# Routing 6250 graph nodes to eight experts: four token buffers, unequal chunks, and the other half of the first normalisation on VectorE

## The chip, the core and the metric

The kernel runs on one core of one Trainium2 chip. The metric is the device time of one execution in microseconds (us). Lower is better.

## What is computed

The program is one layer of a graph network. `x` holds 6250 nodes of 256 features. The nodes are normalised, go through three rounds of graph attention over 206,250 edges (8 heads of 32 features) and, beside that, through a linear attention. The sum is the residual `x`. The last part is a mixture of experts with 8 experts, of which each node takes two:

```
xn = _layernorm(x)
x  = x + gnn(xn, src, dst) + mix(xn)

t      = _layernorm(x)                       # the tokens
probs  = softmax(t @ router_w.T)             # 8 experts
rw, re = top_k(probs, 2);  rw = rw / sum(rw)
out    = x + t + sum over the two picks of rw * (gelu(t @ w1[e] + b1[e]) @ w2[e] + b2[e])
```

## The kernel before, in words

The 6250 nodes are padded to 49 tiles of 128 rows. The program is a row of blocks, and all engines meet at the end of each one: `prologue`, three times `edge_pass` (with `next_nodes` between them), and then `route`, `experts` and `combine`, which share the buffers made in `feed_forward`. Inside a block every engine runs its own written order, and only semaphores tie the engines together. `wait_ge(sem, k)` stops an engine until `sem` has reached `k`; `need` is the same and leaves the wait out when `k` is zero.

**`prologue` (lines 154 to 524)** does two things at once. It normalises `x` and multiplies it by the first weights, in 7 chunks of 7 tiles, and VectorE meanwhile makes tables of the edges (`last`, `path`, `group_idx`, `loc`, `key`, `prev`, `flag`, `follow`). Per chunk, `stats(n)` on VectorE gives mean and variance, `root(n)` on ScalarE the square root, `inverse(n)` on VectorE the reciprocal. The normalising itself is split by the parity of the chunk: for even `n` VectorE makes a `shift` and ScalarE's `norm(n)` writes the seven tiles; for odd `n` VectorE writes them itself, in `inverse(n)`. TensorE then transposes (`turn`) and multiplies (`multiply`), two tiles (a lot) at a time, and ScalarE copies both results out of PSUM (`copy_xt`, `copy_rows`). The order on ScalarE is fixed: `root(n + 1)` stands ahead of the copies of chunk `n`, and `norm(n + 1)` stands behind the second lot of chunk `n` where `n + 1` is even. The order on VectorE is fixed too: `stats(0)`, the table work up to `group_idx`, `inverse(0)`, more table work, `stats(1)`, `inverse(1)`, `stats(2)`, `stats(3)`, `inverse(2)`, and only then the tables that need the gathered edges (line 311 on), with the remaining `stats` and `inverse` strewn between them. `inverse(5)` stands behind the work on `prev`, which is read back from memory.

**`route` (lines 1432 to 1762)** takes the 49 tiles in 7 chunks of 7. For chunk `n`:

- SyncE loads the residual into one of three buffers `xin`.
- VectorE's `normalise(n)` divides the sums of the graph attention (`graph`), adds them (line 1564) and makes the statistics; `inverse(n)` follows ScalarE's `root(n)`.
- ScalarE's `norm(n)` writes the tokens into `tok[:, n % 2]`, one of two buffers.
- TensorE transposes the tokens (`turn`), ScalarE copies them out, and TensorE multiplies them by the router (`score`).
- VectorE subtracts the largest logit (`logits`), adds tokens and residual (`rest`, line 1583), and after ScalarE's `Exp` finds the two best experts (`picks`).
- TensorE counts how many tokens picked each expert (`rank_picks`), and VectorE turns the counts into row numbers, `slot_i` (`places`).
- GpSimd (POOL in the profile) scatters the tokens to their experts' rows in `slots_d`: per tile two indirect DMAs of 128 rows of 258 words, 98 in all, each counted in `scattered[n % 2]`.

On VectorE step `n` runs `normalise(n)`, `places(n - 2)`, `inverse(n)`, `logits(n - 1)`, `rest(n - 1)`, `picks(n - 1)`. On ScalarE it runs `root(n)`, `norm(n)`, the `Exp` of chunk `n - 1`, and the copies of chunk `n`. A token buffer is written again only when the scatters that read it have landed:

```
def norm(n):
    act.wait_ge(inv_ready, n + 1)
    need(act, T.scattered[n % 2], 16 * 2 * G * (n // 2))
```

The same wait stands in `picks` and `places`. `experts` starts when all 98 scatters have landed.

Of the kernel before, what the change touches and what calls it, by code (L numbers as in the profile page):

```python
# [12 lines left out]
P = 128  # L13
# [52 lines left out]
CHUNK_TILES = 7  # L66
UNIT, UNIT_BITS = 256, 8
# [86 lines left out]
def prologue(nc, T, x, src_t, W, al, ar, dst_last, dst_groups):  # L154
# [3 lines left out]
    with ExitStack() as ctx:  # L158
# [6 lines left out]
        def ps(name):  # L165
# [49 lines left out]
        w_loaded, stat, var_ready, rooted, inv_ready, normed, normed_odd, turned, xt_out, row_done, row_out, er_out = map(sem, (  # L215
            "w_loaded", "stat", "var", "rooted", "inv", "normed", "normed_odd", "turned", "xt_out", "row", "row_out", "er_out"))
# [14 lines left out]
        with nc.Block() as block:  # L231
            @block.vector
            def _(dve):
# [23 lines left out]
                def inverse(n):  # L257
# [3 lines left out]
                    if n % 2 == 0:  # L261
                        dve.scalar_tensor_tensor(shift[:, one], mv[:, one, 0], -1.0, inv[:, one], ALU.mult, ALU.mult
                                                 ).then_inc(inv_ready, 1)
                    else:
# [4 lines left out]
                        s.then_inc(normed_odd, 1)  # L269
# [4 lines left out]
                stats(0)  # L274

# [12 lines left out]
                inverse(0)  # L288
# [129 lines left out]
            def _(act):  # L418
# [43 lines left out]
                norm(0)  # L462
                for n in range(CHUNKS):
                    if n + 1 < CHUNKS:
                        root(n + 1)
                    for k in range(LOTS):
# [5 lines left out]
                        if k == 1 and n + 1 < CHUNKS and n % 2 == 1:  # L472
# [959 lines left out]
def route(nc, T, router_t, w1, b1, w2, b2):  # L1432
# [3 lines left out]
    with ExitStack() as ctx:  # L1436
# [8 lines left out]

        G = CHUNK_TILES
        CHUNKS = NT // G
        LOTS = -(-G // 2)
        wide = [P, G, EXPERTS]
        ones = sb("ones", [P, P])  # L1450
# [6 lines left out]
        tok = sb("tok", [P, 2, G, XROW])  # L1457
# [40 lines left out]
        with nc.Block() as block:  # L1498
            @block.sync
            def _(sp):  # L1500
                sp.dma_start(rt_sb[:, :, :], router_t.rearrange("(c p) n -> p c n", p=P)).then_inc(loaded, 16)
                for n in range(CHUNKS):
                    need(sp, based, n - IN + 1)
                    sp.dma_start(xin[:, n % IN, :, :], T.base_d[n * G * P:(n + 1) * G * P, :]
                                 .rearrange("(t p) f -> p t f", p=P)).then_inc(x_in[n % IN], 16)
                    if n == 1:
# [8 lines left out]
            def _(pool):  # L1515
# [13 lines left out]
                pool.memset(resets[:, :, 0:1], 0.0).then_inc(ready, 1)  # L1529
                pool.memset(resets[:, :, 1:G], 1.0).then_inc(ready, 1)  # L1530
                pool.wait_ge(T.blanked, 16 * 2 * NG)
                for n in range(CHUNKS):
                    pool.wait_ge(slots_ready, n + 1)
                    for t in range(G):
                        for i in range(2):
                            pool.indirect_dma_start(  # L1536
                                T.slots_d, bass.IndirectOffsetOnAxis(ap=slot_i[:, n % 2, i, t:t + 1].bitcast(U32),
                                                                     axis=0),
                                tok[:, n % 2, t, :], None).then_inc(T.scattered[n % 2], 16)
                for u in range(2):  # L1540
                    pool.wait_ge(T.scattered[u], 16 * 2 * G * slot_total(CHUNKS, u, 2))

            @block.vector
            def _(dve):
# [8 lines left out]

                def normalise(n):

                    chunk = T.acc[:, n * G * ROW:(n + 1) * G * ROW]
                    w = heads_of(chunk, HD + 1)
                    y = xin[:, n % IN, :, :]
                    link(dve.tensor_scalar(den[:, :].unsqueeze(2), w[:, :, HD:HD + 1], 1e-30, None, ALU.max))
                    link(dve.reciprocal(den[:, :], den[:, :]))  # L1560
                    link(dve.tensor_tensor(graph[:, :, :].rearrange("p t (h k) -> p (t h) k", k=HD), w[:, :, 0:HD],
                                           den[:, :].unsqueeze(2).to_broadcast([P, G * HEADS, HD]), ALU.mult))
                    dve.wait_ge(x_in[n % IN], (n // IN + 1) * 16)
                    link(dve.tensor_tensor(y, y, graph[:, :, :], ALU.add))
                    for t in range(G):
                        link(dve.bn_stats(st[:, t, :], y[:, t, :]), wait=t == G - 1)
                    for t in range(G):
                        link(dve.bn_aggr(mv[:, t, :], st[:, t, :]), wait=t == G - 1)
                    need(dve, rooted, n)
                    dve.tensor_scalar(sd[:, :].unsqueeze(2), mv[:, :, 1:2], EPS, None, ALU.add  # L1570
                                      ).then_inc(var_ready, 1)

                def inverse(n):
                    dve.wait_ge(rooted, n + 1)
                    link(dve.reciprocal(inv[:, n % 2, :], inv[:, n % 2, :]))
                    dve.scalar_tensor_tensor(shift[:, n % 2, :], mv[:, :, 0], -1.0, inv[:, n % 2, :], ALU.mult,
                                             ALU.mult).then_inc(inv_ready, 1)

                def rest(n):

                    chunk = T.acc[:, n * G * ROW:(n + 1) * G * ROW]
                    dve.wait_ge(tok_ready, n + 1)
                    dve.tensor_tensor(chunk.rearrange("p (t r) -> p t r", r=ROW)[:, :, 0:FEAT], xin[:, n % IN, :, :],
                                      tok[:, n % 2, :, 0:FEAT], ALU.add).then_inc(based, 1)

                def logits(n):

                    dve.wait_ge(lg_done, n + 1)
                    by_tile = lg_ps[:, 0:G * EXPERTS].rearrange("p (t e) -> p t e", e=EXPERTS)
                    link(dve.tensor_reduce(red[:, :].unsqueeze(2), by_tile, AX.X, ALU.max))  # L1590
# [500 lines left out]
```

## Time and profile before

| what | value |
| --- | --- |
| three runs, median (lowest to highest) | 7079.74 us (7077.76 to 7083.6) |
| the profiled execution: its time | 7070.03 us |
| the profiled execution: its span, first to last instruction | 7068.3 us |
| prologue, first instruction to the first gather of the edges | 0 to 108.2 us |
| route, from the meeting before it to its last scatter's end | 6471.9 to 6754.8 us |

A time in the rows below is a start, in us from the first instruction of the span; the number behind it is a duration. What stands in square brackets is how long the engine had been idle and what ended that.

### The profile page before, as it was taken

The numbers are of one execution on the slowest core, as the hardware profiler recorded it, in microseconds if no ns is written. First come the engines' busy times: TensorE is split into PE (matmuls) and PEld (weight loads), VectorE is DVE, ScalarE is ACT, GpSimd is POOL, SyncE is SP. The second block draws the span as 40 slices with busy tenths as digits, with TensorE's granted clock in tenths as the row PEclk, the third lists the DMA queues.
The fourth block names the chain that finished last, engine by engine and source line by source line (L and its number), as shares of the span: only waits on it lengthen the run. The fifth ranks groups of instructions, "written<-read, shape, count | busy, mean of one in ns | idle before, by whom it ended". The sixth has DMA issues, their size and how long they took to land. (4 is left out here: it accounts for less than half of the span.)

```text
span 7068.3 us, 125714 instructions
## 1 busy us (share of the span) xinstructions
PE 4895.8 (69%) x22524; PEld 3545.5 (50%) x22525; DVE 4958.6 (70%) x11873; ACT 3580.3 (51%) x9084; POOL 4863.0 (69%) x5105
## 2 busy tenths in 40 slices
PE   5777777777766777777777766667677776665265
PEld 3555555555444555555555545455445554444264
DVE  6777777777775777777777776677767677776434
ACT  5555555555544555555555544444444444443222
POOL 4777777777773777777777773777777777774342
PEclk8787777887887777778777878788878788877587
DMA  7555555555553555555555553555555555544135
GB/s 213 159 160 160 155 159 157 159 155 160 159 156 112 158 157 160 159 157 158 160 159 155 157 159 114 150 151 151 150 148 153 151 152 150 149 141 133 53 113 184
DMA packets 613016, 1068.08 MB, mean 151 GB/s; under 512 B 201754, under 2 KB 402694, under 8 KB 612618
## 3 DMA queue, kind: packets, MB, share of 16 engines
q0 software_dynamic: 246464, 697.34, 36.2%
q1 hardware_dynamic: 315290, 320.19, 14.7%
q10 hardware_dynamic: 50992, 48.10, 2.1%
q14 instruction: 241, 1.97, 0.1%
q8 instruction: 29, 0.48, 0.0%
HBM read 935.93 MB, written 129.10 MB: 151 GB/s over the span
## 5 line engine op out<-in xcount | busy, mean ns | idle before, releaser
L602 POOL DMA_INDIRECT g_rows<-rows_d,idx x4848 | 4609.1, 951 | 1560.0 <-issue 1444.5
L1109 PE MATMUL sum_ps<-weighted,hot 128*128 128x264 f32 x10848 | 3579.1, 479 | 6.7 <-DVE weighted L826 3.6
L1109 PEld LDWEIGHTS sum_ps<-weighted,hot 128*128 128x128 f32 x10848 | 2401.0, 237 | 486.9 <-issue 89.5
L958 ACT ACTIVATE square<-row,neg_loc 128x128 f32<-128x128 f32 x5424 | 1722.3, 388 | 151.9 <-ACT hot L961 25.0
L826 DVE TENSOR_TENSOR weighted<-g_rows,ex_ps 128x1024 f32<-128x1024 f32 x1356 | 1619.6, 1215 | 169.1 <-ACT ex_ps L974 168.6
L1072 PE MATMUL turn_ps<-ident,e 128*128 128x128 f32 x339 | 133.8, 395 | 1506.9 <-DVE e L760 1506.9
L961 ACT ACTIVATE hot<-square,one 128x512 f32<-128x512 f32 x1356 | 978.9, 722 | 150.8
L967 ACT ACTIVATE resc<-ex_ps 128x8 f32<-128x8 f32 x339 | 60.3, 178 | 1666.2 <-PE ex_ps L1092 1666.2
L1072 PEld LDWEIGHTS turn_ps<-ident,e 128*128 128x128 f32 x339 | 55.1, 163 | 1682.4 <-issue 996.8
L844 DVE TENSOR_TENSOR acc<-acc,sum_ps 128x264 f32 x1356 | 574.3, 423 | 333.9 <-issue 277.4
L754 DVE TENSOR_TENSOR pre<-g_rows,er_ps 128x32 f32<-128x32 f32 x1356 | 207.5, 205 | 542.2 <-POOLq L586 308.3
L974 ACT ACTIVATE ex_ps<-below_m 128x128 f32<-128x128 f32 x339 | 95.3, 281 | 799.8 <-DVE below_m L817 799.8
L736 DVE TENSOR_SCALAR hot_t<-loc_row,col 128x2176 bf16<-128x2176 bf16 x339 | 450.0, 1327 | 0.0
L1063 PEld LDWEIGHTS er_ps<-er,hot_t 128*128 128x128 bf16 x5424 | 199.7, 100 | 110.7 <-issue 73.4
L766 DVE TENSOR_TENSOR_SCAN er_ps<-flags,turn_ps 128x128 f32<-128x128 f32 x339 | 146.0, 431 | 138.9 <-PE turn_ps L1072 138.9
L1063 PE MATMUL er_ps<-er,hot_t 128*128 x5424 | 194.6, 176 | 50.8 <-DVE hot_t L736 50.3
L1536 POOL DMA_INDIRECT slots_d<-k_tok,k_slot_i x98 | 101.8, 1039 | 179.9 <-DVE k_slot_i L1645 151.8
L817 DVE TENSOR_TENSOR below_m<-e,turn_ps 128x128 f32<-128x128 f32 x339 | 97.1, 286 | 175.9 <-PE turn_ps L1098 174.9
L1098 PE MATMUL turn_ps<-ident,bwd 128*128 128x128 f32 x339 | 121.0, 357 | 128.7 <-DVE bwd L811 128.5
L1935 POOL DMA_INDIRECT homes_d<-x_y,x_home_i x112 | 108.8, 971 | 131.6 <-issue 105.2
L742 DVE TENSOR_REDUCE er_ps<-er_ps 128x128 f32<-128x384 f32 x339 | 189.0, 558 | 2.9 <-PE er_ps L1063 2.9
L834 DVE TENSOR_TENSOR acc<-acc,resc 128x264 f32 x339 | 147.7, 436 | 61.6 <-DVE acc L844 37.0
(272 smaller groups left out, 5461.8 us busy)
## 6 DMA issues: line engine op xcount, KB each, us to landing
loc_row<-loc_d SPq DMA_DIRECT2D x339, 512.0 KB
g_rows<-rows_d,idx POOLq DMA_INDIRECT x4848
slots_d<-blank SPq DMA_DIRECT2D x226, 258.0 KB
flags<-flag_d SPq DMA_DIRECT2D x2712, 8.1 KB
m_xt<-xt_d ACTq DMA_DIRECT2D x147, 128.0 KB
x_slots<-slots_d SPq DMA_DIRECT2D x56, 258.0 KB, 2.8
rows_d<-g_rows SPq DMA_DIRECT2D x14, 924.0 KB, 4.2
c_y<-homes_d SPq DMA_DIRECT2D x14, 896.0 KB, 11.8
```

The source lines that it names most:

```text
L602: pool.indirect_dma_start(S.rows[:, at, :], None, T.rows_d[l], bass.IndirectOffsetOnAxis(ap=T.idx[:, u, k * LOT + j:k * LOT + j + 1].bitca ...
L736: dve.tensor_scalar(S.hot_t[:, :, 0:P], S.loc_row[:, u, :], T.col[:, 0:1], None, ALU.is_equal).then_inc(S.hot_t_ready, 1)
L742: dve.tensor_reduce(S.fwd.rearrange("p (t h) -> p t h", h=HEADS).unsqueeze(3), S.er_ps[:, 0:GT * 3 * HEADS].rearrange("p (t k h) -> p t h ...
L754: dve.tensor_tensor(S.pre[:, one].rearrange("p (t h) -> p t h", h=HEADS), el[:, :, :, HD], S.fwd[:, one].rearrange("p (t h) -> p t h", h=H ...
L826: dve.tensor_tensor(out[:, :, 0:HD], raw[:, :, 0:HD], S.ex[:, v * m:(v + 1) * m].unsqueeze(2).to_broadcast([P, m, HD]), ALU.mult).then_inc ...
L834: dve.tensor_tensor(heads_of(w, HD + 1), heads_of(w, HD + 1), S.resc.unsqueeze(2).to_broadcast([P, HEADS, HD + 1]), ALU.mult).then_inc(S.s ...
L844: dve.tensor_tensor(w, w, S.sum_ps[v % SUMS][:, 0:ROW], ALU.add).then_inc(S.added, 1)
L958: nc.scalar.activation(S.square[:, j, :], T.row[:, :], ACT.Square, bias=at).then_inc(S.squared, 1)
L961: nc.scalar.activation(S.hot[:, u, 4 * q:4 * q + 4, :], S.square[:, :, :], ACT.Relu, scale=-1.0, bias=T.one[:, 0:1]).then_inc(S.squares_re ...
L1063: i = nc.tensor.matmul(S.er_ps[:, t * 3 * HEADS:(t + 1) * 3 * HEADS], S.hot_t[:, t, 0:P], T.er3_flat[:, bass.ds(d[t // BT] * 3 * HEADS, 3 ...
L1072: nc.tensor.transpose(S.e_t, S.e[:, :], T.ident[:, :]).then_inc(S.e_t_ready, 1)
L1109: i = nc.tensor.matmul(S.sum_ps[v % SUMS][:, 0:ROW], S.hot[:, u, t, :], S.weighted[:, u, t, :], start=(t % BT == 0), stop=(t % BT == BT - 1))
```

## The change

Two places are edited.

In `prologue` the parity of the normalising is turned round: VectorE writes the even chunks (0, 2, 4, 6) and ScalarE the odd ones (1, 3, 5). `inverse(0)`, which now holds the seven normalising instructions of chunk 0, moves from behind `group_idx` to right behind `stats(0)`. ScalarE's `norm(0)` ahead of the loop is gone, and `norm(n + 1)` stands in the loop where `n` is even.

In `route` the chunks have sizes 2, 5, 7, 7, 7, 7, 7, 7 (eight of them), and there are four token buffers and four sets of `slot_i` in place of two. A token buffer thus waits for the scatters of chunk `n - 4`. The scatters still count in two semaphores, by parity, so GpSimd itself now waits, ahead of the scatters of chunk `n`, until those of chunk `n - 2` have landed (`sent(n - 2)`). The weights of the experts are loaded behind the load of the third chunk, not the second. The instructions on a chunk of `g` tiles are the old ones on `g` tiles.

```diff
+ROUTE_SIZES = (2, 5, 7, 7, 7, 7, 7, 7)
...
                     link(dve.reciprocal(inv[:, one], inv[:, one]))
-                    if n % 2 == 0:
+                    if n % 2 == 1:
                         dve.scalar_tensor_tensor(shift[:, one], mv[:, one, 0], -1.0, inv[:, one], ALU.mult, ALU.mult
                                                  ).then_inc(inv_ready, 1)
                     else:
...
-                        s.then_inc(normed_odd, 1)
+                        s.then_inc(normed_even, 1)
...
                 stats(0)
+                inverse(0)
...
                 link(dve.tensor_copy(group_idx[:, :], group_of[:, :]), "group_idx")
-                inverse(0)
...
-                    pe.wait_ge(normed_odd if n % 2 else normed, n // 2 + 1)
+                    pe.wait_ge(normed if n % 2 else normed_even, n // 2 + 1)
...
                 root(0)
-                norm(0)
...
-                        if k == 1 and n + 1 < CHUNKS and n % 2 == 1:
+                        if k == 1 and n + 1 < CHUNKS and n % 2 == 0:
                             norm(n + 1)
...
-        G = CHUNK_TILES
-        CHUNKS = NT // G
-        LOTS = -(-G // 2)
+        SIZES = ROUTE_SIZES
+        CHUNKS = len(SIZES)
+        G = max(SIZES)
+        FIRST = [sum(SIZES[:n]) for n in range(CHUNKS + 1)]
+        LOTS = [-(-g // 2) for g in SIZES]
+        SLOTS_TOK = 4
...
+        def sent(n):
+
+            return 16 * 2 * sum(SIZES[m] for m in range(n % 2, n + 1, 2)) if n >= 0 else 0
...
-        tok = sb("tok", [P, 2, G, XROW])
+        tok = sb("tok", [P, SLOTS_TOK, G, XROW])
...
-        slot_i = sb("slot_i", [P, 2, 2, G], I32)
+        slot_i = sb("slot_i", [P, SLOTS_TOK, 2, G], I32)
...
-                    if n == 1:
+                    if n == 2:
                         for to, w in ((T.w1_sb, w1), (T.w2_sb, w2)):
...
                     pool.wait_ge(slots_ready, n + 1)
-                    for t in range(G):
+                    need(pool, T.scattered[n % 2], sent(n - 2))
+                    for t in range(SIZES[n]):
...
-                    need(dve, T.scattered[u], 16 * 2 * G * (n // 2))
+                    need(dve, T.scattered[n % 2], sent(n - SLOTS_TOK))
...
-                    need(dve, T.scattered[n % 2], 16 * 2 * G * (n // 2))
-                    dve.tensor_copy(slot_i[:, n % 2, :, :], slot[:, :, :]).then_inc(slots_ready, 1)
+                    need(dve, T.scattered[n % 2], sent(n - SLOTS_TOK))
+                    dve.tensor_copy(slot_i[:, n % SLOTS_TOK, :, 0:g], slot[:, :, 0:g]).then_inc(slots_ready, 1)
...
                     act.wait_ge(inv_ready, n + 1)
-                    need(act, T.scattered[n % 2], 16 * 2 * G * (n // 2))
-                    for t in range(G):
-                        a = nc.scalar.activation(tok[:, n % 2, t, 0:FEAT], xin[:, n % IN, t, :], ACT.Identity,
+                    need(act, T.scattered[n % 2], sent(n - SLOTS_TOK))
+                    for t in range(SIZES[n]):
+                        a = nc.scalar.activation(tok[:, n % SLOTS_TOK, t, 0:FEAT], xin[:, n % IN, t, :], ACT.Identity,
```

## Rows read from the trace of the kernel before

**Rows 1.** Stages: window, its us, busy us (instructions) per engine, clock, DMA share, GB/s.

```profile
0.00:108.00 108.00, 63.49 (x310) 51.55 (x311) 65.56 (x202) 51.76 (x118) 20.37 (x37) 0.97 0.81 233
6558.00:6755.00 197.00, 43.45 (x188) 39.38 (x188) 71.92 (x254) 32.86 (x59) 85.91 (x84) 0.50 0.19 65
```

**Rows 2.** Instruction groups of route: busy us, mean ns, idle before and its releasers.

```profile
L1536 POOL DMA_INDIRECT slots_d<-k_tok,k_slot_i x98 | 101.8, 1039 | 179.9 <-DVE k_slot_i L1645 151.8 <-issue 28.0
...
L1702 ACT ACTIVATE k_tok<-k_x,k_shift,k_inv 128x256 f32<-128x256 f32 x49 | 24.8, 588 | 115.5 <-DMA slots_d<-k_tok,k_slot_i 114.6 <-DVE k_shift L1576 0.9
```

**Rows 3.** Timeline of POOL in route: scatters of chunks 0, 1 and the last two.

```profile
6515.87 2.63 POOL L1536 DMA_INDIRECT slots_d<-k_tok,k_slot_i  x1 [42.75 <-DVE k_slot_i L1645]
...
6557.40 0.96 POOL L1536 DMA_INDIRECT slots_d<-k_tok,k_slot_i  x1 [22.31 <-DVE k_slot_i L1645]
6558.67 1.91 POOL L1536 DMA_INDIRECT slots_d<-k_tok,k_slot_i  x1 [0.30 <-issue]
6560.89 0.97 POOL L1536 DMA_INDIRECT slots_d<-k_tok,k_slot_i  x1 [0.30 <-issue]
...
6719.42 1.63 POOL L1536 DMA_INDIRECT slots_d<-k_tok,k_slot_i  x1 [0.30 <-issue]
...
6753.79 0.97 POOL L1536 DMA_INDIRECT slots_d<-k_tok,k_slot_i  x1 [0.30 <-issue]
```

**Rows 4.** Timeline of VectorE in route: one step, from picks to rest.

```profile
6541.85 0.21 DVE L1600 TENSOR_REDUCE k_red<-k_prob 128x7 f32<-128x56 f32 x1 [24.25 <-ACT k_prob L1712]
...
6546.62 0.21 DVE L1559 TENSOR_SCALAR k_den<-acc 128x56 f32<-128x56 f32 x1
...
6547.40 2.02 DVE L1561 TENSOR_TENSOR k_graph<-acc,k_den 128x1792 f32<-128x1792 f32 x1
...
6554.63 0.21 DVE L1632 COPY k_total<-k_place_ps 128x56 f32<-128x56 f32 x1
...
6557.27 0.17 DVE L1576 SCALAR_TENSOR_TENSOR k_shift<-k_mv,k_inv 128x7 f32<-128x7 f32 x1
...
6557.73 2.01 DVE L1583 TENSOR_TENSOR acc<-k_x,k_tok 128x1792 f32<-128x1792 f32 x1
```

**Rows 5.** Timeline of ScalarE in the same step: the tokens are written.

```profile
6536.71 3.55 ACT L1702 ACTIVATE k_tok<-k_x,k_shift,k_inv 128x256 f32<-128x256 f32 x7 [23.89 <-DMA slots_d<-k_tok,k_slot_i]
```

**Rows 6.** Timelines of ScalarE and VectorE at the end of route and the start of experts.

```profile
6700.46 3.55 ACT L1702 ACTIVATE k_tok<-k_x,k_shift,k_inv 128x256 f32<-128x256 f32 x7 [22.70 <-DMA slots_d<-k_tok,k_slot_i]
...
6715.36 0.22 DVE L1632 COPY k_total<-k_place_ps 128x56 f32<-128x56 f32 x1 [5.01 <-PE k_place_ps L1752]
...
6765.81 0.43 DVE L1907 COPY x_w_now<-f_w 128x512 f32 x1 [32.31 <-PEq L1498]
```

**Rows 7.** Timeline of VectorE in route: the add of chunk 0 and of chunk 2.

```profile
6477.71 2.02 DVE L1564 TENSOR_TENSOR k_x<-k_x,k_graph 128x1792 f32<-128x1792 f32 x1 [1.54 <-DMA k_x<-base_d]
...
6507.32 2.02 DVE L1564 TENSOR_TENSOR k_x<-k_x,k_graph 128x1792 f32<-128x1792 f32 x1
```

**Rows 8.** Timeline of VectorE in the prologue: chunk 1 normalised, inverse(2), tables.

```profile
29.68 2.35 DVE L267 TENSOR_SCALAR xs<-xs,mv,inv 128x256 f32<-128x256 f32 x7
...
38.73 0.20 DVE L260 RECIPROCAL inv<-inv 128x7 f32<-128x7 f32 x1 [0.49 <-ACT inv L426]
...
41.39 2.05 DVE L311 TENSOR_SCALAR loc<-dst_v,win_base 128x512 f32<-128x512 int32 x4 [2.26 <-DMA dst_v<-in_dst_groups,group_idx]
...
70.59 2.29 DVE L326 TENSOR_TENSOR prev<-key,prev 128x2048 f32<-128x2048 f32 x1 [5.56 <-DMA prev<-key_d]
```

**Rows 9.** Timeline of ScalarE in the prologue: norm(0), roots of chunks 1, 4 and 6.

```profile
22.82 3.55 ACT L432 ACTIVATE xs<-xs,shift,inv 128x256 f32<-128x256 f32 x7 [5.08 <-DVE shift L262]
29.20 0.21 ACT L426 ACTIVATE inv<-sd 128x7 f32<-128x7 f32 x1 [2.84 <-DVE sd L254]
...
60.31 0.21 ACT L426 ACTIVATE inv<-sd 128x7 f32<-128x7 f32 x1 [2.09 <-DVE sd L254]
...
79.91 0.21 ACT L426 ACTIVATE inv<-sd 128x7 f32<-128x7 f32 x1 [1.85 <-DVE sd L254]
```

More of the change, by code:

```diff
@@ L66 @@
 CHUNK_TILES = 7
+ROUTE_SIZES = (2, 5, 7, 7, 7, 7, 7, 7)
+assert sum(ROUTE_SIZES) == NT
 UNIT, UNIT_BITS = 256, 8
@@ L1561, in normalise @@
-                    link(dve.tensor_tensor(graph[:, :, :].rearrange("p t (h k) -> p (t h) k", k=HD), w[:, :, 0:HD],
-                                           den[:, :].unsqueeze(2).to_broadcast([P, G * HEADS, HD]), ALU.mult))
-                    dve.wait_ge(x_in[n % IN], (n // IN + 1) * 16)
-                    link(dve.tensor_tensor(y, y, graph[:, :, :], ALU.add))
-                    for t in range(G):
-                        link(dve.bn_stats(st[:, t, :], y[:, t, :]), wait=t == G - 1)
-                    for t in range(G):
-                        link(dve.bn_aggr(mv[:, t, :], st[:, t, :]), wait=t == G - 1)
+                    g = SIZES[n]
@@ L1569, in normalise @@
+                    dve.wait_ge(x_in[n % IN], (n // IN + 1) * 16)
+                    link(dve.tensor_tensor(y, y, graph[:, 0:g, :], ALU.add))
+                    for t in range(g):
+                        link(dve.bn_stats(st[:, t, :], y[:, t, :]), wait=t == g - 1)
+                    for t in range(g):
+                        link(dve.bn_aggr(mv[:, t, :], st[:, t, :]), wait=t == g - 1)
                     need(dve, rooted, n)
-                    dve.tensor_scalar(sd[:, :].unsqueeze(2), mv[:, :, 1:2], EPS, None, ALU.add
+                    dve.tensor_scalar(sd[:, 0:g].unsqueeze(2), mv[:, 0:g, 1:2], EPS, None, ALU.add
@@ L1579, in rest @@
+                    dve.scalar_tensor_tensor(shift[:, n % 2, 0:g], mv[:, 0:g, 0], -1.0, one, ALU.mult, ALU.mult
+                                             ).then_inc(inv_ready, 1)
                 def rest(n):
-                    chunk = T.acc[:, n * G * ROW:(n + 1) * G * ROW]
+                    g = SIZES[n]
                     dve.wait_ge(tok_ready, n + 1)
-                    dve.tensor_tensor(chunk.rearrange("p (t r) -> p t r", r=ROW)[:, :, 0:FEAT], xin[:, n % IN, :, :],
-                                      tok[:, n % 2, :, 0:FEAT], ALU.add).then_inc(based, 1)
+                    dve.tensor_tensor(chunk_of(n).rearrange("p (t r) -> p t r", r=ROW)[:, :, 0:FEAT],
+                                      xin[:, n % IN, 0:g, :], tok[:, n % SLOTS_TOK, 0:g, 0:FEAT], ALU.add
+                                      ).then_inc(based, 1)
@@ L1618, in picks @@
                                       ).then_inc(picks_ready, 1)
-                    need(dve, T.scattered[u], 16 * 2 * G * (n // 2))
-                    link(dve.tensor_copy(tok[:, u, :, FEAT], token[:, n * G:(n + 1) * G]), wait=False)
-                    link(dve.tensor_copy(tok[:, u, :, FEAT + 1], lowest[0][:, :]), wait=False)
-                    link(dve.tensor_tensor(red[:, :], top[0][:, :], top[1][:, :], ALU.add))
-                    link(dve.tensor_scalar(red[:, :], red[:, :], 1e-12, None, ALU.max))
@@ L1624, in picks @@
[L1624 to L1626 removed]
+                    need(dve, T.scattered[n % 2], sent(n - SLOTS_TOK))
+                    link(dve.tensor_copy(tok[:, u, 0:g, FEAT], token[:, FIRST[n]:FIRST[n + 1]]), wait=False)
+                    link(dve.tensor_copy(tok[:, u, 0:g, FEAT + 1], lowest[0][:, 0:g]), wait=False)
@@ L1790, in experts @@
         x_in = T.x_in
-        routed = [16 * slot_total(NT // CHUNK_TILES, u, 3) if u < 3 else 0 for u in range(IN)]
+        routed = [16 * slot_total(len(ROUTE_SIZES), u, 3) if u < 3 else 0 for u in range(IN)]
         sent = T.sent
```

158 lines of the change are left out of this document (88 added, 70 removed).

## The prediction

> **What bounds the kernel now.** I read first the busy time by stage. In the prologue all engines have work at once and none is full [rows 1]. In route, between 6558 and 6755, VectorE is busy for 72 of 197 us, ScalarE for 33, POOL for 86 [rows 1]. No engine is the bound there; something waits in a ring. The groups of route tell which: POOL sat idle for 152 us until VectorE had made `slot_i`, and ScalarE for 115 us, before it writes tokens, until scatters had landed [rows 2]. Each waits for the other, by way of two token buffers.
>
> The timelines show one turn of that ring. The scatters of chunk 0 run from 6515.87 to 6535.09 (the start of chunk 1 less its idle time) [rows 3]. They land, and only then, at 6536.71, ScalarE writes the tokens of chunk 2 [rows 5]. VectorE, idle for 24.25 us, gets its `Exp` at 6541.85, does `picks`, the next `normalise` and `places` [rows 4], and POOL starts chunk 1 at 6557.40, 22.31 us after it stopped [rows 3]. A turn is 6557.40 - 6515.87 = 41.5 us: about 18 of scatters, 1.6 of landing, 21 of the three other engines. Scatters of one chunk never run beside the work on the next but one.
>
> The prologue is another kind of chain. ScalarE waits for VectorE's statistics at the root of chunk 1 (2.84 us), of chunk 4 (2.09) and of chunk 6 (1.85) [rows 9], and VectorE waits for the gathered edges and for `prev` [rows 8]. All edge passes start behind it, so what it loses or gains moves the end one for one.
>
> **Route: four buffers.** `norm(n)` now waits for chunk n - 4. What runs then without that wait? One step of VectorE, from rows 4 and 5: `normalise` 6546.62 to 6554.63, 8.01 us; `places` and `inverse` to the end of `shift`, 6557.44, 2.81; ScalarE starts the tokens some 0.03 later, and from there to the start of `picks` were 6541.85 - 6536.71 = 5.14; `picks` 6546.62 - 6541.85 = 4.77. The sum is 20.76 us. `logits` and `rest` fit into the 5.14. Rest follows `shift` by 0.46 us [rows 4], so the logits weren't waited for; they came from tokens begun 20.7 us earlier [rows 5], and the new step leaves as much.
>
> POOL needs 14 x (0.97 + 0.30) = 17.8 us for a chunk where nothing disturbs it [rows 3]. Now VectorE works beside it. The one place where they met is line 1583: its 2.01 us lie over the second scatter of chunk 1, which took 1.91 in place of 0.97, and in the last chunk but one 1.63 [rows 3, 4]. So such an instruction costs POOL 0.94 or 0.66. In a new step two more of the same length, lines 1561 and 1564 [rows 4, 7], fall on scatters. Three at 0.94 are 2.8, and a chunk is 20.6 us on POOL against 20.76 on VectorE. The unseen price has bounds: nothing, and the whole instruction, 3 x 2.02 = 6.1, as POOL can't be held longer than VectorE works. I take 0.94, the row of an instruction of the same kind and size, and 1.5 us in all for those that follow each other closely.
>
> The Trainium skill (SBUF — State Buffer, Who interferes with whom) says that a VectorE instruction with two inputs in SBUF contends with GpSimd's reads, and in the same section that `tensor_tensor` was not seen to stall a DMA; by the second alone the end would come some 4 us earlier than mine, but the trace's 1.91 us disagrees with it.
>
> **Route: the small first chunks.** Before, the add of chunk 0 began at 6477.71, when its load had landed [rows 7], and the first scatter at 6515.87 [rows 3]. With two tiles I estimate, from the durations of rows 4 and 5 scaled by tiles: load landed by 6475.8 (not later than 6477.71; not before 6474.5, when `graph` is done), statistics 6477.5, inverse 6478.2; `normalise(1)` with five tiles 5.85, so 6484.05; inverse, tokens, `Exp` and the start of `picks(0)` at 6489.0, its end at 6493.1. Step 2: 8.01 to 6501.1, `places(0)` 2.2, and the first scatter's start-up some 1.0: **6504.3**, 11.6 us earlier. `picks(1)` starts at 6493.1 + 8.01 + 2.6 + 5.14 = 6508.8 and ends at 6513.3. From there steps of 20.76: step 4 starts at 6534.1, and chunk 2's scatters at 6534.1 + 8.01 + 2.34 + 0.45 = 6544.9. Chunks 0 and 1, with 4 and 10 scatters, leave POOL idle; that costs nothing, since VectorE sets the pace.
>
> **Route: the end.** Chunk 5 starts at 6544.9 + 3 x 20.76 = 6607.2. Only `rest` meets it: 17.8 + 0.9, to 6625.9. Chunk 6 is ready when TensorE has counted: before, 6715.36 - 6700.46 = 14.9 us after ScalarE's tokens of the last chunk, and the scatter 2.8 later [rows 6]; now 6607.2 + 17.7 = 6624.9, so it follows without a gap, 18.8 with one `rest`, to 6644.7. Chunk 7 takes 17.8: 6662.5. With the 1.5 above, **6664**. The old end was 6753.79 + 0.97 = 6754.8 [rows 3], and experts began 11 us later [rows 6]; that stays. **Route gains 91 us.** Chunk sizes by themselves would give nothing without the buffers, apart from the 11.6.
>
> **What I cost at nothing.** POOL's wait for chunk n - 2: landing takes 6536.71 - 6535.09 = 1.6 us [rows 3, 5], and the scatters of chunk n - 1, 5 us at the least, lie between; without that cover it would be 1.6 x 6, about 10 us. Behind it on POOL are only scatters. SyncE's weights go behind the third load, so chunk 3's load takes the place that chunk 2's had; that one was in time for the add at 6507.32 [rows 7], and the new one is wanted at some 6516. Eight chunks in place of seven are one more step; its small instructions are counted above.
>
> **Prologue: parity.** VectorE's seven instructions are 2.35 us [rows 8], ScalarE's 3.55 [rows 9]. Chunk 0 is normalised at about 20.4 and not at 22.82 + 3.55 = 26.4 [rows 9]. But ScalarE runs `root(1)` ahead of the copies of chunk 0, and `stats(1)` stands behind the tables on VectorE. These are now 2.35 + 0.5 later for `inverse(0)`, less 0.4 for the old one: root and copies go from 29.20 to 31.7, **+2.5**. TensorE's early start ends at that wait.
>
> Next, `norm(1)` lies inside chunk 0 and delays its later copies and `root(2)`; `inverse(2)`, at 38.73 before [rows 8], comes at some 43.5, and writes seven tiles for 2.35 more, so that line 311 starts at 46.0 and not at 41.39. That is 4.7 us on the tables, `prev` goes from 70.59 to 75.2 [rows 8], and `inverse(5)`, behind two instructions of 3.6 us on it, to 79. Now it is ScalarE that needs it, in the middle of chunk 4, about 74.4 by my count of the copies (8.2 us a chunk, 3.1 more where a norm is in it): it waits **4.8**, with TensorE behind it. `norm(3)` waits **0.9** for the later `inverse(3)`. What goes is the 2.09 and 1.85 at the roots [rows 9], since VectorE is ahead of ScalarE there. Both orders have three norms in the loop. Sum: 2.5 + 0.9 + 4.8 - 3.9 = 4.3; I take **+4.5**, between 0 (no wait at `inverse(5)`) and +8 (the old waits stay too).
>
> **Sum.** -91 + 4.5 = -86.5. The profiled execution took 7070.0 (span 7068.3 and 1.7 around it), so 6983.5. The three runs lie 9.7 above it at the median, 7079.74; I predict for such runs 7079.74 - 86.5 = **6993**.
>
> **Rivals.**
> *POOL becomes the bound.* If each of the three long instructions holds POOL for its whole 2.02 us, a chunk takes 23.9 from chunk 2 on: 6544.9 + 3 x 23.9 + 19.8 + 19.8 + 17.8 = 6674, a time of 7003; if all of VectorE's some 18 us a step slow it at 0.94 in 2.01, a chunk is 26.2 and the time about 7012. For it: 1.91. Against it: scatters ran at 0.97 beside the short instructions of `picks` [rows 3]. The lock for a whole instruction is what the Trainium skill's section named above states; in part the trace agrees, with 0.94 of 2.01.
> *A step is longer than 20.76*, by a wait that the old ring hid, say 3 us in each of six: 7011.
> *The prologue gains:* if chunk 0's six us carried through, 7079.74 - 91 - 6 = 6983. Against it: `root(1)`.
> *Slower.* Scatters come in a nearly unbroken stream. If each then cost what the very first cost, 2.63 + 0.30 [rows 3], route would end at 6504.3 + 98 x 2.93 = 6791, and the time be 7121. It decides from 2.5 us a scatter on. Against it: from 6719.42 to 6753.79 are 26 intervals without a gap, 1.32 us each [rows 3].
> *No change:* ScalarE's wait is only moved to POOL. Against it: the landing is covered, as shown.
>
> **Numbers.** Forecast 0.65 (its own range 6985 to 7001), POOL the bound 0.17, longer step 0.07, prologue gains 0.07, slower 0.03, no change 0.01. A range from 6981 to 7014 holds all but the last two and the edges. About 0.2% can be told from no change here; so faster 0.96, same 0.01, slower 0.03.
>
> **What would show it.** First scatter 9 to 14 us earlier after the start of route; starts of chunks 2 to 5 some 21 us apart; no idle time before ScalarE's tokens that ends with a DMA; second scatters near 1.9 us, and more of these; line 311 near 46 and the first gather of edges at about 113, not 108. A prologue shorter than before, chunks 24 us or more apart, or POOL waiting for scatters, would prove me wrong.

## The result, and the profile after

The changed kernel takes 6992.3 us, median of four runs (6989.31 to 6994.72), beside 7080.23 us (7077.76 to 7083.6) for the kernel before: a ratio of 0.9875, 95% interval 0.9858 to 0.9892. The profiled execution took 6994.72 us, its span 6993.0 us.

The two profiled executions, cut at the same four marks:

| stage | before, us | after, us | difference |
| --- | --- | --- | --- |
| start to the first gather of the edges | 108.2 | 112.7 | +4.5 |
| first gather to the start of route (three edge passes) | 6363.7 | 6374.8 | +11.1 |
| route: its start to the end of the last scatter | 282.9 | 192.0 | -90.9 |
| of it: start to the first scatter | 44.0 | 31.9 | -12.1 |
| after the last scatter: experts and combine | 313.5 | 313.5 | 0.0 |

Nothing was changed in the edge passes. They took 6363.6 us in a second execution of the old kernel and 6365.2 in a second one of the new, and 6363.6 to 6368.4 in all other executions, so the +11.1 is this execution's. The gain is made in route. Its size depends on the execution too: the old route took 282.9, 283.1 and 278.6 us in three executions, the new one 191.6 to 192.0 in four, so it is worth 87 to 91 us.

The groups of route, as in [rows 2]:

```profile
L1549 POOL DMA_INDIRECT slots_d<-k_tok,k_slot_i x98 | 112.3, 1146 | 78.3 <-DVE k_slot_i L1674 50.3 <-issue 28.0
L1732 ACT ACTIVATE k_tok<-k_x,k_shift,k_inv 128x256 f32<-128x256 f32 x49 | 25.0, 588 | 15.6 <-DVE k_shift L1595 15.6
```

ScalarE's wait for landed scatters, 114.6 us before, is gone: what is left of its idle time, 15.6 us, ends with VectorE's `shift`. POOL's wait for `slot_i` fell from 151.8 to 50.3 us. The work itself grew: 98 scatters are busy for 112.3 us and not 101.8.

The windows of the prologue and of route from chunk 1 on, with the columns of [rows 1]:

```profile
0.00:112.60 112.60, 65.32 (x310) 53.17 (x311) 67.47 (x209) 48.38 (x111) 21.16 (x37) 0.93 0.84 224
6539.10:6679.50 140.40, 51.62 (x234) 46.65 (x234) 90.72 (x313) 41.40 (x74) 107.30 (x94) 0.51 0.32 108
```

POOL is now busy for 107 of 140 us there. With 0.30 us between any two of the 94 scatters that is 28 more, 135 of 140.

POOL's timeline: the starts of chunks 0 to 3, the three disturbed scatters of chunk 3, and the last scatter ([rows 3] before):

```profile
6519.37 2.06 POOL L1549 DMA_INDIRECT slots_d<-k_tok,k_slot_i  x1 [30.50 <-DVE k_slot_i L1674]
...
6539.10 0.96 POOL L1549 DMA_INDIRECT slots_d<-k_tok,k_slot_i  x1 [13.84 <-DVE k_slot_i L1674]
...
6560.08 0.97 POOL L1549 DMA_INDIRECT slots_d<-k_tok,k_slot_i  x1 [5.07 <-DVE k_slot_i L1674]
...
6581.42 0.97 POOL L1549 DMA_INDIRECT slots_d<-k_tok,k_slot_i  x1 [0.30 <-DVE k_slot_i L1674]
6582.70 1.77 POOL L1549 DMA_INDIRECT slots_d<-k_tok,k_slot_i  x1 [0.30 <-issue]
...
6592.43 2.72 POOL L1549 DMA_INDIRECT slots_d<-k_tok,k_slot_i  x1 [0.30 <-issue]
6595.45 1.75 POOL L1549 DMA_INDIRECT slots_d<-k_tok,k_slot_i  x1 [0.30 <-issue]
...
6678.53 0.97 POOL L1549 DMA_INDIRECT slots_d<-k_tok,k_slot_i  x1 [0.30 <-issue]
```

Chunks 1 and 2 still wait for VectorE, 13.84 and 5.07 us; from chunk 3 on POOL has no gap longer than the 0.30 us between any two scatters. Chunks 2 and 3 start 21.34 us apart, where chunks 0 and 1 started 41.5 apart before.

VectorE's timeline over the same stretch ([rows 4] before), then ScalarE's, where two chunks' tokens are written ([rows 5]):

```profile
6578.29 0.22 DVE L1662 COPY k_total<-k_place_ps 128x56 f32<-128x56 f32 x1
...
6580.72 0.38 DVE L1674 CAST k_slot_i<-k_slot 128x14 int32<-128x14 f32 x1
...
6581.15 0.17 DVE L1595 SCALAR_TENSOR_TENSOR k_shift<-k_mv,k_inv 128x7 f32<-128x7 f32 x1
...
6581.61 2.02 DVE L1602 TENSOR_TENSOR acc<-k_x,k_tok 128x1792 f32<-128x1792 f32 x1
6586.50 0.21 DVE L1624 TENSOR_REDUCE k_red<-k_prob 128x7 f32<-128x56 f32 x1 [2.87 <-ACT k_prob L1743]
...
6590.45 0.37 DVE L1644 TENSOR_SCALAR k_red<-k_red 128x7 f32<-128x7 f32 x1
...
6591.49 0.21 DVE L1576 TENSOR_SCALAR k_den<-acc 128x56 f32<-128x56 f32 x1
...
6592.27 2.03 DVE L1578 TENSOR_TENSOR k_graph<-acc,k_den 128x1792 f32<-128x1792 f32 x1
6594.33 2.02 DVE L1581 TENSOR_TENSOR k_x<-k_x,k_graph 128x1792 f32<-128x1792 f32 x1
...
6599.50 0.22 DVE L1662 COPY k_total<-k_place_ps 128x56 f32<-128x56 f32 x1
```

```profile
6560.14 3.55 ACT L1732 ACTIVATE k_tok<-k_x,k_shift,k_inv 128x256 f32<-128x256 f32 x7 [2.51 <-DVE k_shift L1595]
...
6581.36 3.55 ACT L1732 ACTIVATE k_tok<-k_x,k_shift,k_inv 128x256 f32<-128x256 f32 x7 [2.60 <-DVE k_shift L1595]
```

Each disturbed scatter lies beside one of the three long adds and divisions. The step of VectorE, 6578.29 to 6599.50, is 21.2 us.

Last, the table chain of the prologue ([rows 8] before):

```profile
45.34 2.04 DVE L313 TENSOR_SCALAR loc<-dst_v,win_base 128x512 f32<-128x512 int32 x4
...
70.24 2.29 DVE L328 TENSOR_TENSOR prev<-key,prev 128x2048 f32<-128x2048 f32 x1 [1.64 <-DMA prev<-key_d]
```

The tables start 3.95 us later than before, and `prev` 0.35 us earlier.

### The profile page after: what moved, and what is told of

The parts are those of the page before. It is cut to its first block and busy times, and to the rows that moved or that the text cites. A ratio compares the mean times of both kernels' runs of the same rounds, so it can differ in the third digit from the quotient of the medians.

```text
span 6993.0 us, 125771 instructions
## 1 busy us (share of the span) xinstructions
PE 4879.4 (70%) x22528; PEld 3533.8 (51%) x22529; DVE 4971.3 (71%) x11921; ACT 3579.8 (51%) x9081; POOL 4867.5 (70%) x5109
## 5 line engine op out<-in xcount | busy, mean ns | idle before, releaser
L1030 PE MATMUL kv_ps<-wkv,m_xt 128*128 128x512 f32 x392 | 186.3, 598 | 0.0
```

The costliest lines, as they stand in the source:

```text
L1030: t = nc.tensor.matmul(S.kv_ps[:, :], S.xt[:, c * P:(c + 1) * P], S.wkv[:, c, :], start=(c == 0), stop=(c == FC - 1))
```

## The experiments

Each ratio below is to runs of the kernel before on the same chip, with its 95% interval. In the expectations the theories differ from run to run; A is the prediction's own account as it then stood, B the rival to it. The medians of the kernel before were 7075.42 us for the first four kernels, 7074.61 for the next four, 7073.11 for the rest. "First gather" is the mark of the table above.

**The two halves by themselves.** `route_only` keeps the old prologue and takes the new route; `prologue_only` does the opposite.

Some lines of each edit, set against the changed kernel, `route_only` first:

```diff
-                    if n % 2 == 1:
+                    if n % 2 == 0:
...
-                inverse(0)
...
+                norm(0)
```

```diff
-ROUTE_SIZES = (2, 5, 7, 7, 7, 7, 7, 7)
...
-        SLOTS_TOK = 4
...
+        CHUNKS = NT // G
...
+        tok = sb("tok", [P, 2, G, XROW])
```

> The route part alone, with the prologue of the kernel before. Theory A, the two parts of the change add up: the first gather of edges comes at 108 us as before, not at 112.7; route, from the meeting before it to its last scatter's end, stays at 192 us; the time is 6992.3 - 4.5 = 6988. Rival B, the 4.5 us are only a difference between two executions: first gather again near 112 and 6992 us.

> The prologue part alone, with the route of the kernel before. Theory A: first gather at 112 to 113 us, route 283 us as before, time 7080.2 + 4.5 = 7085. Rival B: first gather at 108, time 7080. Rival C, the earlier transposes carry through and the changed kernel's late prologue was chance: first gather at 102, time 7074.

`route_only`: 6983.16 us, 0.9868 (0.9851 to 0.9884), route 191.6 us. `prologue_only`: 7073.92 us, 0.9998 (0.9989 to 1.0008), route 283.1 us. The gain is all route's. The prologue's half moves the time by nothing that was measured; its interval, -8 to +6 us, doesn't exclude +4.5. But the first gather, one line's first start in each kernel's trace, says more:

```profile
L604 POOL DMA_INDIRECT g_rows<-rows_d,idx x4848: 940/946/1205, 115.1 to 6458.8; - x194
```

```profile
L601 POOL DMA_INDIRECT g_rows<-rows_d,idx x4848: 940/946/1198, 110.5 to 6453.8; - x194
```

(Line, count, shortest, median and longest duration in ns, first and last start.) The old prologue, in `route_only`, reaches it at 115.1; the new one, in `prologue_only`, at 110.5. The 108.2 of the profile before was no fixed point.

**Buffers and sizes apart.** `two_buffers` is the changed kernel with two buffers, `even_chunks` the changed kernel with seven chunks of 7.

```diff
-        SLOTS_TOK = 4
+        SLOTS_TOK = 2
```

```diff
-ROUTE_SIZES = (2, 5, 7, 7, 7, 7, 7, 7)
+ROUTE_SIZES = (7, 7, 7, 7, 7, 7, 7)
```

> The changed kernel with two token buffers in place of four; the chunks stay 2, 5 and six of 7. Theory A, the buffers are what broke the ring: from chunk 2 on starts of scatters lie 41 us apart again, route lasts about 294 us (a chunk more than before in the ring), time 6992.3 + 102 = 7094. Rival B, the sizes and the wait on POOL do part of it: starts 21 to 35 us apart, time between 6992 and 7060.

> The changed kernel with seven chunks of 7 tiles in place of 2, 5 and six of 7; the four buffers stay. Theory A, every step of VectorE costs nearly its full 21 us once the buffers are there, so a step of 2 or 5 tiles is a step spent on too little: the first scatter comes 44 us after the start of route and not 31.9, but the third chunk from the end starts at 44 + 4 x 21.2 = 129 us in place of 136.3, and route lasts 129 + 55.6 = 184.5 us; time 6992.3 - 7.5 = 6985. Rival B, the small chunks' earlier first scatter is kept to the end: route 192 + 12 = 204 us, time 7004.

`two_buffers`: 7088.22 us, 1.0021 (1.0011 to 1.0031), route 294.3 us. The groups and POOL's timeline show the old ring:

```profile
L1732 ACT ACTIVATE k_tok<-k_x,k_shift,k_inv 128x256 f32<-128x256 f32 x49 | 24.9, 587 | 120.4 <-DMA slots_d<-k_tok,k_slot_i 119.5 <-DVE k_shift L1595 0.9
```

```profile
6575.55 0.97 POOL L1549 DMA_INDIRECT slots_d<-k_tok,k_slot_i  x1 [22.29 <-DVE k_slot_i L1674]
...
6616.70 0.96 POOL L1549 DMA_INDIRECT slots_d<-k_tok,k_slot_i  x1 [22.67 <-DVE k_slot_i L1674]
```

ScalarE waits 119.5 us for landed scatters, and chunks start 41.15 us apart. Without the other two buffers the whole gain is gone. POOL's new wait for chunk n - 2 costs nothing here: no idle time of POOL in this trace ends with a DMA.

`even_chunks`: 6975.93 us, 0.9862 (0.9845 to 0.9878), route 182.7 us, 9.3 less than with the small chunks. Its group and its first and last scatter:

```profile
L1549 POOL DMA_INDIRECT slots_d<-k_tok,k_slot_i x98 | 111.4, 1136 | 70.1 <-DVE k_slot_i L1674 40.6 <-issue 29.5
```

```profile
6521.80 2.63 POOL L1549 DMA_INDIRECT slots_d<-k_tok,k_slot_i  x1 [40.58 <-DVE k_slot_i L1674]
...
6661.72 0.97 POOL L1549 DMA_INDIRECT slots_d<-k_tok,k_slot_i  x1 [0.31 <-issue]
```

POOL waits for `slot_i` once, 40.58 us, and never again: 98 scatters take 140.9 us, against 160.1 in the changed kernel. The first scatter comes 9.9 us later (41.8 us into route), but the 13.84 and 5.07 us ahead of chunks 1 and 2 are gone: 192.0 + 9.9 - 18.3 (the two gaps, less the usual 0.30 each) - 0.9 (less holding, 112.3 - 111.4) = 182.7, as measured. Small first chunks let POOL start early and then starve. About 2 us of the 9.3 are not the sizes': TensorE's clock was higher in this execution at chunk 0 (shown below at `even_exp_first`).

**Who sets the pace, VectorE or POOL?** In `exp_first` ScalarE does the `Exp` of chunk n - 1 ahead of `norm(n)`, and VectorE the `logits` of n - 1 ahead of `places(n - 2)`, which shortens VectorE's step. In `rest_twice` VectorE does the add of `rest` a second time, with the same result: 2 us more work a step.

```diff
                     normalise(n)
+                    if n > 0:
+                        logits(n - 1)
...
                         root(n)
-                        norm(n)
...
+                    if n < CHUNKS:
+                        norm(n)
```

In `rest(n)` of `rest_twice`, ahead of the add that is there:

```diff
+                    link(dve.tensor_tensor(chunk_of(n).rearrange("p (t r) -> p t r", r=ROW)[:, :, 0:FEAT],
+                                           xin[:, n % IN, 0:g, :], tok[:, n % SLOTS_TOK, 0:g, 0:FEAT], ALU.add))
```

> The changed kernel with the Exp of chunk n - 1 ahead of the token writing of chunk n on ScalarE, and logits(n - 1) ahead of places(n - 2) on VectorE, so that VectorE's 2.87 us of waiting in each step goes and a step is about 18.3 us in place of 21.2. Theory A, from chunk 2 on POOL is as full as VectorE (17.9 us of scatters and 3.4 of holding), so only the three steps before chunk 2's scatters get shorter: route 192.0 - 8.7 = 183 us, starts of chunks 2 to 5 still 21 us apart. Theory B, VectorE alone sets the pace and POOL has slack: starts 18 to 19 us apart and route about 175 us.

> The changed kernel with line 1602, the add of tokens and residual, done twice in each step (the same values are written again). The second one, 2.1 us, fits into the 2.87 us in which VectorE waits for the Exp. Theory A, an instruction with two inputs in SBUF holds POOL, and POOL is full: 0.9 to 1.8 us more of holding for each of the chunks 1 to 6, so route is 5 to 10 us longer, 197 to 202, and two scatters a chunk more take 1.7 us or longer. Theory B, POOL has slack or such an instruction doesn't hold it: route stays at 192 to 193 us.

`exp_first`: 6975.73 us, 0.9865 (0.9848 to 0.9881), route 181.45 us. One step of VectorE, and POOL's chunks 1 and 2:

```profile
6563.15 0.21 DVE L1576 TENSOR_SCALAR k_den<-acc 128x56 f32<-128x56 f32 x1
...
6581.17 0.21 DVE L1576 TENSOR_SCALAR k_den<-acc 128x56 f32<-128x56 f32 x1
```

```profile
6520.53 2.80 POOL L1549 DMA_INDIRECT slots_d<-k_tok,k_slot_i  x1 [10.78 <-DVE k_slot_i L1674]
...
6538.47 2.80 POOL L1549 DMA_INDIRECT slots_d<-k_tok,k_slot_i  x1 [1.66 <-DVE k_slot_i L1674]
```

VectorE's step fell to 18.02 us, but the chunks behind these two start 20.5 to 22.3 us apart without a gap: there POOL is the bound. Nearly all that was gained lies ahead of that: the first scatter 2.7 us earlier, gaps of 10.78 and 1.66 us for 13.84 and 5.07. So in the changed kernel POOL (14 x 1.27 + 3.34 = 21.1 us a chunk) and VectorE (21.2) run neck and neck.

`rest_twice`: 6989.57 us, 0.9881 (0.9864 to 0.9897), route 193.5 us. Neither theory held as it was put. VectorE's and POOL's timelines:

```profile
6573.97 2.02 DVE L1602 TENSOR_TENSOR acc<-k_x,k_tok 128x1792 f32<-128x1792 f32 x1
6576.02 2.02 DVE L1604 TENSOR_TENSOR acc<-k_x,k_tok 128x1792 f32<-128x1792 f32 x1
6578.86 0.21 DVE L1626 TENSOR_REDUCE k_red<-k_prob 128x7 f32<-128x56 f32 x1 [0.81 <-ACT k_prob L1745]
```

```profile
6575.06 1.77 POOL L1549 DMA_INDIRECT slots_d<-k_tok,k_slot_i  x1 [0.30 <-issue]
6577.13 1.75 POOL L1549 DMA_INDIRECT slots_d<-k_tok,k_slot_i  x1 [0.30 <-issue]
...
6585.56 1.85 POOL L1549 DMA_INDIRECT slots_d<-k_tok,k_slot_i  x1 [0.30 <-issue]
6587.72 1.76 POOL L1549 DMA_INDIRECT slots_d<-k_tok,k_slot_i  x1 [0.30 <-issue]
```

The second add hides in VectorE's wait for the `Exp` (2.87 us before, 0.81 left). It does hold a scatter, 1.75 us. But the scatter that took 2.72 takes 1.85, since it now starts later in the instruction that holds it. The sum of a chunk stays the same: chunks 3 to 5 start 21.1 us apart, against 21.2. The 1.5 us of route are lost behind them: chunks 5, 6 and 7 start 20.8 and 19.2 us apart, against 19.8 and 18.4.

**Both improvements without the prologue's half**, and the changed kernel again:

`even_exp_first` has the edits of `exp_first`, the prologue of the kernel before, and seven chunks of 7; `after_again` has no edit.

```diff
-                    if n % 2 == 1:
+                    if n % 2 == 0:
...
-ROUTE_SIZES = (2, 5, 7, 7, 7, 7, 7, 7)
+ROUTE_SIZES = (7, 7, 7, 7, 7, 7, 7)
...
                         root(n)
-                        norm(n)
```

> Four buffers, seven chunks of 7 tiles, the Exp ahead as in the run exp_first, and the prologue of the kernel before. POOL never waits between its first and last scatter once chunks are equal (it took 140.9 us for the 98 in the run even_chunks). Theory A, holding is a price per long VectorE instruction and stays: first scatter 39 us after the start of route, the last one ends 140 us later, route 179 us, against 182.7 in even_chunks; time some 12 us under the changed kernel. Theory B, with shorter steps fewer long instructions fall on scatters: route 170 to 175 us.

> The changed kernel once more, for a comparison on one chip and another execution's trace: route 192 us, first gather of edges between 110 and 113 us, ratio to the kernel before 0.9875 within its interval.

`even_exp_first`: 6976.9 us, 0.9863 (0.9846 to 0.9879), route 182.6 us, no less than `even_chunks` and 3.6 more than forecast. From the first scatter to the end are 137.8 us, 3.1 less than there. But the first scatter comes 44.8 us into route, 3 us later: VectorE waits for the logits of chunk 0 for 5.75 us, where `even_chunks` waited 2.24. The matmuls that make them, in `even_chunks` and then here:

```profile
6499.32 3.31 PE L1773 MATMUL k_lg_ps<-k_rt,k_tok_t 128*128 128x8 f32 x28 [0.53 <-ACT k_tok_t L1749]
```

```profile
6497.95 6.14 PE L1776 MATMUL k_lg_ps<-k_rt,k_tok_t 128*128 128x8 f32 x28 [0.53 <-ACT k_tok_t L1752]
```

The same 28 matmuls take 2.83 us longer. TensorE's granted clock over them was 0.99 in the one and 0.50, the lower of its two levels, in the other. It isn't the edit: the profile before has 6.14 us there and a wait of 5.07, `before_again` 3.29 us and 2.21. The first scatter came 44.0 us into route in the first and 42.0 in the second. So the clock makes 2 of the 3 us, and the order of the edit some 0.8 (44.8 against 44.0). In both kernels TensorE had stood still for 16.6 us and then transposed for 3.3 us; why the clock rose in one execution and not in the other stays open. Whether the two edits add up can't be told from this pair: 182.6 less 2.0 would be 180.6, an estimate, where 179 was forecast. `after_again`: 6981.43 us (6979.81 to 6982.48), 0.987 (0.9853 to 0.9886), route 191.8 us, first gather 110.5.

**What sets the end of the prologue?** `stats_first` gives ScalarE its `root(1)`, and so the copies of chunk 0, as early as it can; the price is that the tables start later. `before_again` is the kernel before, profiled once more.

```diff
                 inverse(0)
+                stats(1)
+                inverse(1)
...
-                stats(1)
-                inverse(1)
                 stats(2)
```

> The changed kernel with stats(1) and inverse(1) moved ahead of the tables on VectorE, so that root(1) and the first copies of ScalarE start at about 23 us and not at 30.8, while the tables come 3.9 us later. Theory A, the start of the copies sets the end of the prologue, as the prediction's +2.5 assumed: first gather of edges about 8 us earlier, 103 to 104 us. Theory B, the chain gathered edges, key, inverse(3) sets it, since norm(3) waits there for VectorE: first gather at 111 to 115 us, time as the changed kernel or a few us more.

> The kernel before, another execution's trace. Theory A, its prologue varies with the landing of the gathered edges, and the trace shown of it was an early one: line 311 starts at 43 to 46 us, first gather at 110 to 115. Theory B, its prologue is 108 us long: first gather at 107 to 109. Route 283 us in either.

`stats_first`: 6990.6 us, 0.9886 (0.987 to 0.9903), route 191.8 us. Timelines of ScalarE and VectorE:

```profile
22.77 1.07 ACT L444 ACTIVATE xt<-xt_ps 128x512 f32<-128x512 f32 x2
```

```profile
49.63 2.05 DVE L313 TENSOR_SCALAR loc<-dst_v,win_base 128x512 f32<-128x512 int32 x4 [9.53 <-DMA dst_v<-in_dst_groups,group_idx]
```

The copies began at 22.77, 8 us earlier than in the changed kernel (30.76), and the first gather came at 113.6, no earlier. So the start of the copies doesn't set the end by itself. As the tables began 4.3 us later in this run, it doesn't show how much of the end is theirs. `before_again`: 7071.0 us, one run, first gather 113.0. Its line 311 started at 42.93 and its `prev` at 72.30. Its route took 278.6 us, not the 283 expected: the first scatter came 42.0 us into route, with the logits of chunk 0 at the higher clock as above, and POOL's wait ahead of chunk 5 was 16.75 us for 19.43.

**Nearly even chunks of six.** `sixes_exp_first` has the edits of `exp_first` and chunks that are neither small nor very uneven.

```diff
-ROUTE_SIZES = (2, 5, 7, 7, 7, 7, 7, 7)
+ROUTE_SIZES = (6, 6, 6, 6, 6, 6, 6, 7)
```

> The run exp_first with chunks of seven times 6 and one of 7 in place of 2, 5 and six of 7. POOL waited 12.5 us between scatters in exp_first and none in even_exp_first, whose first scatter came 15.6 us later. With 6 the first comes about 40 us after the start of route, POOL never waits, and 98 scatters with their holding take 138 to 140 us: route about 179 us, against 181.5 in exp_first; time 2 us under that run. Rival, more chunks mean more long instructions on scatters, 142 us or more, and route 182 or longer.

6971.61 us, 0.9855 (0.9838 to 0.9871), route 180.6 us, first scatter 40.6 us into it, and no gap behind that. It has the lowest median of all kernels run, 20.7 us below the first median of the changed kernel and 9.8 below its second, which was taken on the same chip. Its interval overlaps that of the changed kernel; that its route is the faster one is shown by 180.6 against 191.6 to 192.0 in four executions, not by the ratios. From `exp_first` (181.45 us, median 6975.73) and `even_chunks` it can't be told.

## Why the prediction was right, and where it was not

**Route: right, -91 predicted, -90.9 measured.** `two_buffers` shows that the buffers make it. That the two agree to 0.1 us is luck: between the second executions of the two kernels, 278.6 and 191.8 us, the gain is 86.8. The last row of the table varies too, since in the old one of these the first scatter came 42.0 us into route and not 44.0. The terms:

| term | predicted, us | after, us |
| --- | --- | --- |
| `normalise` | 8.01 | 8.01 |
| `places`, `inverse` | 2.81 | 3.03 |
| tokens to the start of `picks`, with the start-up | 5.17 | 5.18 |
| `picks` | 4.77 | 4.99 |
| VectorE's step | 20.76 | 21.21 |
| holding of POOL a chunk | 2.8, and 1.5 in all | 3.34 |
| first scatter earlier by | 11.6 | 12.1 |

The step's 0.45 us come from short instructions that became longer beside POOL: the cast to `slot_i` takes 0.38 us (0.17 at 6556.95 in the old trace), `inverse`'s reciprocal 0.29 (0.20 there), and in `picks` line 1644's `tensor_scalar` 0.37 (0.17). The holding is 1.75 + 0.79 + 0.80 for scatters of 2.72, 1.76 and 1.77. The price of 0.94 was near for a scatter that starts well within the instruction; it is 1.75 for one that starts just behind the instruction's start (0.16 us at 6592.43), and nothing for one that starts just ahead of it (0.19 us at 6581.42, 0.97 us). The hold runs on beyond the instruction's end, so the bound's reason, that POOL can't be held longer than VectorE works, doesn't stand, though no scatter was lengthened by more than 1.83 us, in `exp_first`. Nor was line 1583 met in chunk 1 only: the very first scatter's 2.63 us, by which the rival "Slower" priced them all, is such a hold too (the add of chunk 0 runs from 6515.58 to 6517.60). And what the prediction adds for holding by the end is 0.9 + 1.0 + 1.5 = 3.4 us, not "some 4". The step's excess up to chunk 5, 3 x 0.45, is about what had been set aside as 1.5 in all: from the first scatter to the end were 160.1 us, where the prediction's times give 159.7.

**"Chunk sizes by themselves would give nothing without the buffers, apart from the 11.6"** fell, and so did "that costs nothing, since VectorE sets the pace". With two buffers route is 294.3 us, against 278.6 to 283.1 with sevens; the kernels with sevens also lack POOL's new wait, which cost nothing, and load the weights one chunk earlier, which no run set apart. With four the sizes cost 9.3 us, some 7 without the clock's part. POOL's pace is VectorE's to within 0.1 us, so its idle time behind chunks 0 and 1 is never made up. The forecast of 192 was still right, since it was put together from the starts of chunks and not from that sentence.

**The rival "POOL becomes the bound"** is half true: POOL is full from chunk 2 on, at 21.2 us a chunk and not at the 23.9 or 26.2 that it was given, and `exp_first` shows that POOL's pace stays when VectorE's is shortened. The longer step, the stream of slow scatters and the wait moved to POOL did not come: no wait of POOL in the changed kernel ends with a DMA.

**The total: right, partly by luck.** 6993 was forecast and 6992.3 measured. The sum of -91 and +4.5 is not how it came about: the prologue's term isn't there, and the unchanged edge passes were 11.1 us slower in this profile. The new route gained more elsewhere, 92.3 us in `route_only` and 93.2 in `after_again`, beside 87.9 here.

**Prologue: +4.5 fell as an account.** The difference of the two profiles is +4.5, by chance. Over eight executions of the new order (`stats_first` left out) the first gather comes at 110.1 to 112.7, mean 111.2; over four of the old at 108.2, 112.5, 113.0 and 115.1, mean 112.2. The early steps were right: line 311 at 45.34 (46.0 predicted), the copies at 30.76 (31.7), `norm(3)` waiting 1.14 us (0.9). The step that failed is "`prev` goes from 70.59 to 75.2 [...] and `inverse(5)` [...] to 79 [...]: it waits 4.8". `prev` came at 70.24. ScalarE's wait in chunk 4 was 1.25 us, and for another engine:

```profile
74.54 0.69 ACT L453 ACTIVATE rows<-row_ps 128x272 f32<-128x272 f32 x2 [1.25 <-POOL er L371]
75.11 3.54 ACT L434 ACTIVATE xs<-xs,shift,inv 128x256 f32<-128x256 f32 x7
```

VectorE had been idle for 5.56 us ahead of `prev` [rows 8], and I passed the delay through that slack as if it weren't there. That would be right if the store of `key` and its read-back took a fixed time; they don't. From the issue of the store to `prev` are 19.94 us in the profile before (50.65 to 70.59) and 15.65 after (54.59 to 70.24). It isn't the new order either: in `route_only`, with the old order, line 311 happened to start at 45.95, and the trip took 15.52 us. In twelve executions line 311 starts anywhere from 41.39 to 46.78, and `prev` between 69.23 and 72.36. The windows of before, then of after, show what the store runs into (the second number from the right is the DMA share):

```profile
50.00:54.00 4.00, 4.00 (x23) 3.32 (x22) 3.93 (x10) 2.46 (x6) 1.17 (x2) 0.95 0.94 247
54.00:58.00 4.00, 4.00 (x22) 3.31 (x21) 3.93 (x5) 2.18 (x6) 0.93 (x1) 1.00 1.02 359
58.00:62.00 4.00, 2.52 (x15) 1.96 (x13) 3.86 (x17) 1.70 (x5) 0.41 (x1) 1.00 1.03 370
62.00:66.00 4.00, 3.65 (x20) 2.81 (x18) 2.96 (x15) 3.20 (x8) 0.76 (x2) 1.00 0.83 231
```

```profile
54.00:58.00 4.00, 1.95 (x10) 1.39 (x8) 3.90 (x5) 2.96 (x6) 0.00 (x0) 1.00 1.08 368
58.00:62.00 4.00, 2.88 (x8) 2.13 (x9) 3.90 (x17) 2.29 (x7) 0.93 (x1) 0.75 1.04 363
62.00:66.00 4.00, 4.00 (x20) 3.41 (x19) 3.89 (x11) 2.35 (x6) 1.01 (x2) 0.82 0.71 250
```

The DMA engines are full from 54 to 62 us in both, and the store is done behind that stretch (the read-back is issued at 62.12 and 64.01), whenever it was issued. In the twelve executions the store is issued between 50.65 and 56.13 and the read-back between 62.12 and 65.04. That the full engines are the cause is read from this pattern; no run changed the traffic. What makes one execution's landings early and another's late stays open, and with it what the parity is worth to better than the -8 to +6 us above.

## What to carry to other kernels

Where two engines each wait for the other by way of a buffer, count the buffers that a free-running ring needs, and work out each engine's own pace in it: the slower of them is the next bound, and if two are equal, idle time of either one at the start is lost for good. Before a delay is passed down a chain, look for the idle time ahead of each later link, and for whether that idle time ends with a DMA that keeps its own time. A difference of some us between two single profiles is no measurement: profile each order more than once, or run each half of a change alone. And look at the granted clock of the matmuls on the path before such a difference is put down to an order of instructions.

## What the runs showed of the hardware

A scatter that POOL starts while VectorE runs an f32 `tensor_tensor` on 128x1792 with both inputs in SBUF ends about 0.84 us after that instruction, wherever within it it started: instruction 6581.61 to 6583.63, scatter's end 6584.47; 6592.27 to 6594.30 and 6595.15; 6594.33 to 6596.35 and 6597.20; in `rest_twice` 6576.02 to 6578.04 and 6578.88. The rule holds for smaller ones too: in the profile after, line 1687's on 128x448, 6649.96 to 6650.58, and a scatter's end at 6651.43. In route it holds for all meetings with such an instruction of 0.6 us or longer in the traces before and after, with 0.83 to 0.90 us. A scatter that started first is not held, and doesn't hold VectorE: at 6581.42, 0.19 us ahead of the add, it took 0.97 us, and the add 2.02. The Trainium skill (SBUF — State Buffer, Who interferes with whom) says that a VectorE instruction with two inputs in SBUF contends with GpSimd's reads, and, of VectorE's two-port modes, that the engine that issued first has the shared ports for the whole instruction while the other is fully blocked. The holds here agree with the first, and last to the instruction's end like the second, and 0.84 us beyond. One effect was not foreseen: the holds bring POOL into step with VectorE, so that one more long instruction cost nothing in a steady chunk (`rest_twice`). That reading rests on the timelines; no run took the step apart.

The disturbance goes both ways. The cast of 14 numbers to `slot_i` took 0.17 us with POOL idle and 0.37 to 0.38 in the steps shown beside its scatters, and a `tensor_scalar` of 7 numbers took 0.37 us (line 1644). What counts is where it falls in the scatter. In the traces before and after and those of `route_only`, `even_chunks`, `exp_first`, `rest_twice` and `sixes_exp_first`, casts and `tensor_scalar`s that started 0.55 to 0.74 us behind the start of an undisturbed scatter (0.97 us) took 0.22 to 0.40 us and ended with it, within 0.04 us. Those that started 0.13 to 0.51 us behind took 0.17 to 0.19.
